# Engine loops over two pairs a turn instead of four, with two buffers of duplicated x, in a triangle attention kernel

### What does this kernel compute?

```python
x = -0.0003482 + jax.random.normal(key, (1, 192, 192, 64), jnp.float32)   # b, rows, columns, channels
def _L0_conv_ref(pairwise_repr, mask, w_q, w_k, w_v, w_g, b_g, w_b, w_o):  # H = 4 heads of 32
    x = pairwise_repr
    bias = jnp.einsum('bijd,dh->bhij', pairwise_repr, w_b)
    q = jnp.einsum('brnd,dhe->brhne', x, w_q.reshape(d, h, dh))
    k = jnp.einsum('brnd,dhe->brhne', x, w_k.reshape(d, h, dh))
    v = jnp.einsum('brnd,dhe->brhne', x, w_v.reshape(d, h, dh))
    scores = jnp.einsum('brhie,brhje->brhij', q, k) * scale + bias[:, None]
    scores = jnp.where(mask[:, None, None, None, :], scores, jnp.float32(-1000000000.0))
    attn = jax.nn.softmax(scores, axis=-1)
    o = jnp.einsum('brhij,brhje->brhie', attn, v)
    o = o.transpose(0, 1, 3, 2, 4).reshape(b, n, n, h * dh)
    gates = jax.nn.sigmoid(x @ w_g + b_g)
    return o * gates @ w_o
out = x + _L0_conv_ref(_gn(x), mask, w_q, w_k, w_v, w_g, b_g, w_b, w_o)   # _gn: group norm, 32 groups
```

### Which lines change?

`DEEP`, the number of steps in one turn of the loop and the number of buffers of `x_dup`, goes from 4 to 2. With `STEADY` at 4, 7 steps are written out ahead of the loop, the loop has 44 turns of 2 steps, and 6 steps follow as before. Since a buffer is now used again two pairs later, pair p+3 is fetched in step p once the values of pair p+1 are projected, where pair p+4 was fetched after those of pair p. In the SyncE step the fetch now comes first, then the load for the residual, then the store. Outputs and sums of both rows are read in one operation each, before and after alike.

```diff
-    DEEP = 4
+    DEEP = 2
...
-        FIRST, STEADY, LAST = -3, 8, NP - 4
+        FIRST, STEADY, LAST = -3, 4, NP - 4
...
             def moves(guard):
                 def step(p, turn4):
                     par = turn4 % 2
+                    if runs(p + 1) and runs(p + 3):
+                        sp.wait_ge(v_mm, p + 2)
+                        duplicate(p + 3, 1 - par)
+                    if runs(p):
+
+                        after(sp, out_ok, p - 1)
+                        sp.dma_start(x_nat[:, par, :], x_pairs[bass.ds(p, 1), :, :].rearrange("a p w -> p (a w)")).then_inc(nat_in[par], 16)
                     if runs(p - 2):
                         sp.wait_ge(out_ok, p - 1)
                         sp.dma_start(out_rows[bass.ds(p - 2, 1), :, :].rearrange("a p w -> p (a w)"),
                                      o_out[:, par, :]).then_inc(stored[par], 16)
-                    if runs(p):
-
-                        sp.dma_start(x_nat[:, par, :], x_pairs[bass.ds(p, 1), :, :].rearrange("a p w -> p (a w)")).then_inc(nat_in[par], 16)
-                    if runs(p) and runs(p + DEEP):
-                        sp.wait_ge(v_mm, p + 1)
-                        duplicate(p + DEEP, turn4)
                 steps(sp, step)
 
             for q in range(DEEP):
-                sp.wait_ge(p_norm, 1 if q < 2 else 3)
+                sp.wait_ge(p_norm, 1)
                 duplicate(q, q)
...
                 def project_qk(q, four):
-                    pe.wait_ge(dup_in[four], 8 * (q - four) + 32)
+                    pe.wait_ge(dup_in[four], 16 * (q - four) + 32)
```

### What does the profiler show before the change?

One profiled execution on the slowest core, in us unless ns is written; L12 is line 12 of the kernel. 1 busy time (PEld: TensorE's weight loads), 2 busy tenths in 40 slices (PEclk: granted clock), 3 DMA queues, 4 the chain that ended last, 5 costly groups with the idle time before them and its releaser, 6 DMA issues.

```text
span 884.4 us, 53083 instructions
## 1 busy us (share of the span) xinstructions
PE 677.1 (77%) x23384; PEld 474.3 (54%) x23384; DVE 498.1 (56%) x706; ACT 482.2 (55%) x830; POOL 394.6 (45%) x347
## 2 busy tenths in 40 slices
PE   5686888687787787877777876887877876977884
PEld 4533555465565555555555654555655654655653
DVE  5783665655645545654655645546546546556554
ACT  5485665465555554654554644555655555655661
POOL 5422554534534444543544534445435444445442
PEclk9888999999999998988999989989999999989997
DMA  9510122211211221211212212122122122112111
GB/s 284 157 37 24 27 57 58 58 40 49 64 42 44 56 55 40 59 48 49 57 40 58 57 41 58 41 56 58 44 54 58 39 53 54 49 47 65 43 49 41
DMA packets 57203, 51.09 MB, mean 58 GB/s; under 512 B 7376, under 2 KB 56976, under 8 KB 56976
## 3 DMA queue, kind: packets, MB, share of 16 engines
q1 hardware_dynamic: 56976, 47.48, 20.1%
HBM read 19.14 MB, written 9.44 MB: 32 GB/s over the span
## 4 chain that ended last, share of the span: by engine, by line
PE 42%; issue 23%; ACT 8%; DMA 7%; DVE 7%; SPq 6%; POOL 6%; DVEq 0%; ACTq 0%; POOLq 0%
PE ps L904 20%; PE ps L856 7%; DMA x_dup<-x_all 7%; POOL prob L383 6%; PE ps L880 3%; PE ps L923 3%; ACT o_sb L464 3%; PE ps L842 3%; PE ps L870 3%; DVE den L672 3%; ACT prob L487 2%; SPq L326 2%; SPq L305 2%; DVE prob L652 1%; ACT prob L481 1%
## 5 line engine op out<-in xcount | busy, mean ns | idle before, releaser
L383 POOL TENSOR_TENSOR prob<-prob,ebias 128x384 f32<-128x384 f32 x192 | 268.0, 1417 | 325.9 <-ACT prob L481 325.9
L672 DVE SCALAR_TENSOR_TENSOR den<-e_gate,ps 128x384 f32<-128x384 f32 x96 | 53.2, 555 | 345.9 <-ACT o_sb L464 345.9
L679 DVE RECIPROCAL rec<-den 128x192 f32<-128x192 f32 x192 | 245.2, 1319 | 0.0
L856 PE MATMUL ps<-x_dup,w_qk 64*32 64x384 f32 x1536 | 111.2, 548 | 96.4 <-issue 83.7
L904 PE MATMUL ps<-prob,ones_e 64*32 64x192 f32 x4608 | 152.0, 332 | 38.2 <-issue 37.7
L459 ACT ACTIVATE qk<-ps 128x768 f32<-128x768 f32 x96 | 77.9, 811 | 160.6 <-PE ps L856 160.1
L377 POOL TENSOR_TENSOR o_gated<-o_sb,rec 128x384 f32<-128x384 f32 x96 | 96.2, 1002 | 119.6 <-DVE rec L679 119.6
L904 PE MATMUL ps<-prob,v_keys 64*32 64x192 f32 x4608 | 133.6, 359 | 12.8 <-issue 3.9
L652 DVE TENSOR_TENSOR prob<-ps,bias 128x384 f32<-128x384 f32 x192 | 136.2, 750 | 12.1 <-PE ps L842 12.0
L904 PEld LDWEIGHTS ps<-prob,ones_e 64*32 64x32 f32 x4608 | 104.2, 110 | 68.2 <-issue 61.7
L481 ACT ACTIVATE prob<-ps 128x384 f32<-128x384 f32 x192 | 115.3, 651 | 34.7 <-PE ps L842 34.6
(11 more groups left out here) (102 smaller groups left out, 390.3 us busy)
## 6 DMA issues: line engine op xcount, KB each, us to landing
x_dup<-x_all SPq DMA_DIRECT2D x192, 96.0 KB, 2.7
x_all<-in_x SPq DMA_DIRECT2D x12, 768.0 KB, 6.8
x_nat<-in_x SPq DMA_DIRECT2D x96, 96.0 KB, 2.8
out<-o_out SPq DMA_DIRECT2D x96, 96.0 KB, 2.5
mask_u<-in_L_conv_mask SPq DMA_DIRECT2D x6, 0.1 KB, 5.4
wv_in<-in_L_conv_w_v SPq DMA_DIRECT2D x2, 32.0 KB, 5.9
wg_in<-in_L_conv_w_g SPq DMA_DIRECT2D x2, 32.0 KB, 6.0
wq_sb<-in_L_conv_w_q SPq DMA_DIRECT2D x1, 32.0 KB, 6.4
```

Source lines behind the costliest of these rows:

```text
L383: pool.tensor_tensor(tile, tile, six(ebias[:, :, :, :], part), ALU.mult).then_inc(p_high, 1)
L679: dve.reciprocal(rec[:, par, r, :], den[:, r, :]).then_inc(rec_ok, 1)
L856: last = pe.matmul(qk_ps[cols, a, :], w_qk[rows, cols], x_dup[rows, four, :, :].rearrange("p r n -> p (r n)"), start=True, stop=True, tile ...
```

### How fast was the old version?

| what | before |
|---|---|
| time, median of 3 (lowest, highest) | 882.51 us (881.55, 891.63) |
| the profiled execution, its own time | 886.78 us |
| its span in the profile | 884.4 us |
| TensorE matmul busy | 677.1 us, 77% |
| VectorE / ScalarE / GpSimd busy | 498.1 / 482.2 / 394.6 us |
| mean granted TensorE clock | 0.929 of full speed |
| chain that ended last, by engine | PE 42%, issue 23%, ACT 8%, DMA 7%, DVE 7% |
| steps written out, and in the loop | 17, and 84 in 21 turns |

### What happened to the run time?

The kernel now needs 21.4% less time.

The kernel after took 695.96 us (694.86 to 697.59, 4 runs), beside 884.13 us for the kernel before on the same chip (881.55 to 891.63, 4 runs). The ratio is 0.786, with a 95% interval of 0.781 to 0.791. The change took 21% off the time, where 977 us had been forecast.

The account below looks back on a forecast made before the run. The prediction took TensorE, busy 77% of the span, to set the pace of the pair loop. Its terms, +87 + 15 - 12 + 5 = +95 us, gave 977 us, range 952 to 1000.

Parts of the forecast that it names:

- The idle time without a releaser: TensorE's idle time that nothing in the profile releases: 83.7 us at a step's first matmul, 41.6 us inside attend matmuls.
- The price of jumping back: At TensorE's loop jump: a gap of about 3.8 us each, 23 added jumps on the path, +87 us.
- The slow restart: First projection after a jump takes 1.54 us instead of 0.88, 0.66 us more; +15 us for 23 jumps.
- The matmuls themselves stay: TensorE's matmuls, the bulk of each step, were to stay as they were, with no term in the sum.
- The short gaps while attending: Gaps inside attend matmuls, 0.62 us each, in every step but a turn's first; about 20 go, -12 us.
- The fetch of x: Fetch of x goes out at about the same moment, maybe 0.3 us later; some 5 us more of waits.
- The strongest way to the other side: Jump gap belongs to loop body length; if two steps stay loaded, 80 us vanish, about 800 us; faster by over 2%: 0.04.

Follow-up runs that it names:

- the kernel of 1687 instructions: Kernel after with TensorE's loop at four steps, gates and projection out as matmuls of 128 output rows instead of four of 32: 860.11 us.
- the merged kernel at two steps: Kernel after with TensorE's loop kept at two steps, gates and projection out as matmuls of 128 output rows instead of four of 32: 781.84 us.

### Why was the prediction wrong?

The prediction was wrong in direction: it said 977 us, slower with a chance of 0.93, and the kernel took 695.96 us, where the kernel before took 884.13 us. Step by step:

- **The idle time without a releaser was the thing to look at: right.** The prediction named the 83.7 us at the first matmul of a step and the 41.6 us while attending as what stood on TensorE's path. They gave about half of the gain: together 125.3 us before and 27.3 us after, 98.0 us of the 188.9 us between the two spans.
- **"The price of jumping back", 3.8 us for each of 23 added jumps, +87 us: this step failed.** It took the gap for a cost of the jump, and multiplied it by the number of jumps. It is the cost of a body that is no longer in TensorE's instruction memory. With 1975 TensorE instructions a turn, the trace shows nine 16 KB blocks of instructions fetched in every turn; with 990 it shows none, and the jump leaves a gap of 0.2 us. The main cause of the 188 us is that TensorE's loop body now stays loaded and is no longer fetched anew in every turn. With TensorE's loop alone put back at four steps the kernel took 918.2 us. With TensorE's loop at two and the four other engines' at four it took 697.5 us. (Both had the two buffers and the new order of the fetches; a short TensorE loop beside four buffers was not run.) In one kernel with a body of 1687 instructions, turns that fetched one block took 28.9 us and turns that fetched eight took 35.3 us.
- **The slow restart, +15 us more: the sign was wrong for the same reason.** The first projection after a gap of 3.84 us ran in 1.54 us instead of 0.88, and the granted clock of the eight microseconds from its start was 0.68, between its two levels of 1.2 and 2.4 GHz. With the gap gone the clock stays: from 125 to 650 us of the kernel after it reads 1.00. In the loop the lower level was granted for 92 us before and for none after. So the change took the slow restarts away instead of adding 23. In the kernel of 1687 instructions a fetched turn was at 0.90 and TensorE busy 2.6 us longer.
- **"The matmuls themselves stay", put at nothing: this was wrong too.** The same 23384 matmuls kept TensorE busy for 677.1 us before and 592.4 us after, 84.7 us less. The clock is at most some 46 us of that, an estimate from its means: 0.071 of 884.4 us were lost to it before and 0.024 of 695.5 us after. The rest goes with the fetched body, but was not taken apart further.
- **The short gaps while attending, -12 us: right in sign, too small.** They were put down to the place of a step within the turn. They too are waits for instructions: they went from 41.6 to 11.7 us, and with TensorE's loop alone put back at four steps they were 41.0 us again. Most of what is left are gaps of at most 0.3 us.
- **The fetch of x, +5 us: right that it is small, wrong in sign.** With all loops at four steps, two buffers and the new order took 907.0 us, and four buffers and the old order, with the loop begun at the same step, 907.6 us. The waits for x went from 11.3 to 0.6 us, but not because of the buffers: they were 0.6 us too with TensorE's loop alone put back at four steps, and there was none with four buffers, the old order and the loop begun four steps earlier. In the loop of the kernel before they stand where one block of instructions ends and the next begins. In four turns x had landed 2.0 us or more before that place, and TensorE stood idle there for 0.58 to 0.86 us all the same. So waits for instructions are mixed into this row; how many of the 11.3 us they are is open.
- **The strongest way to the other side, "the gap belongs to the length of the body", 800 us at a chance of 0.04: the right mechanism with the wrong size and far too small a chance.** Its 80 us counted the jumps alone. A fetched body also slows the steps between the jumps, by gaps at the ends of blocks and by longer busy time. Before, a turn of four steps took 34.0 us, of which 3.8 us are the jump: 7.55 us a step. After, a step takes 6.2 us. 84 steps of 1.3 us are 111 us, beside 80 us for the jumps. That sum, 191 us, was to be had from the trace of the kernel before in part: nine blocks of instructions in each turn of 34 us meant a body that is loaded again each time, and nine in each of 21 turns are 189 of the 214 blocks of the whole span.

### What carries over to other kernels?

When idle time has no releaser, look at the queue that fetches instructions before pricing a jump: if it moves the whole body in every turn, a shorter body can be worth far more than fewer jumps, and unrolling past what stays loaded costs twice, at the jump and in every step. Count the instructions of the one engine that sets the pace; here TensorE's 990 stayed, 1687 stayed half the time and 1975 never did, while the loops of the other engines could be of two or four steps. Splitting by engine (one engine's loop long, the others short, and the reverse) settles such a question in two runs.

### What did the runs show of the hardware that was not expected?

- The same loop can be kept in one turn and fetched in the next: with 1687 instructions, 9 turns of 21 fetched one block and 12 fetched eight or nine.
- Where a fetched loop begins matters: beginning it four steps earlier, with one turn more, cost 3.5% (907.6 against 877.8 us), with the same nine blocks a turn. In a fetched body TensorE's stops come about 256 recorded instructions apart, and where the body begins decides which work they interrupt.
- In this kernel one f32 matmul of 128 output rows was dearer than four of 32 beside each other. In the projection out, the four blocks took 1.58 us as wide ones and 0.63 us as sixteen narrow ones, and the kernel with wide ones there and in the gates took 781.8 us against 696.0. The gates alone went from 0.53 to 0.60 us. The first row is of the merged kernel at two steps, the second of the kernel after, both timelines:

```profile
402.81 1.58 PE L922 MATMUL ps<-wo_sb,o_gated 128*128 128x64 f32 x8 [0.30 <-DVE den L675]
```

```profile
410.82 0.63 PE L924 MATMUL ps<-wo_sb,o_gated 128*32 128x64 f32 x32 [0.29 <-DVE den L673]
```
